# Layer 1 of a graph network in one block, and its transposed edge counts made in layer 0

## The chip, the cores and the metric

The kernel runs on one core of a Trainium2 chip. The metric is device time of one execution in microseconds (us). A core has five engines with a queue of instructions each: TensorE (PE; its weight loads are PEld), VectorE (DVE), ScalarE (ACT), GpSimd (POOL), and SyncE (SP), whose queue issues all transfers (DMAs) here. They meet at semaphores only. SBUF is the memory of 128 partitions the engines work on, PSUM the eight banks that TensorE writes, DRAM what lies outside.

## What is computed

Two layers over a graph of 1250 nodes with 512 features and 41,250 directed edges. Layer 0 is a graph network and a linear attention, then causal attention of 8 heads and a soft mixture of 8 experts. Layer 1, cut to what matters:

```python
xn = layernorm(x)
# graph part: deg counts a node's out-edges and one loop; A[row, col] counts edges
agg = segment_sum((deg**-0.5)[row] * (deg**-0.5)[col] * xn[col], row)
g = relu(agg @ weight)
# mix part: 8 heads of 64 features, 32 slices
m = (xn @ W_in + b_in) by heads
q, k, v = softmax(m @ Wq, over slices), softmax(m @ Wk, over nodes), m @ Wv
kv = sum over nodes of k * v                 # 32 x 64 for each head
x = x + g + concat(q @ kv) @ W_out + b_out
x = x + mixture(layernorm(x))                # top 2 of 8 experts
```

## The kernel before

The nodes lie in T = 10 tiles of P = 125 rows, the features in KC = 4 pieces of 128. `c.x` holds x, `c.adj` the counts of edges [source row, tile, destination], 6.25 MB, made first and kept in SBUF. The graph product of layer 0 needs the counts as they are, that of layer 1 needs them turned.

Work is written as stages, each a block of one program for each engine. Between blocks all engines meet, and `c.recycle()` adds a barrier and clears the semaphores. Inside a block the order of each engine is written by hand, and waits name semaphores.

Two forms of matrix product are used. Plain fp32 is one matmul, which the profile records twice. A split product (`split_product`, L1856) takes both factors as a high part in a rounded type (fp32r) and the remainder in the same type, and adds three matmuls: high x high, high x low, low x high. The split costs one ScalarE copy (high) and one VectorE or GpSimd subtraction (low). Counts are small whole numbers and need no split, so a graph product (`counted_sum`, L895) is two matmuls a tile of counts. `by_counts` (L906) loads one value into a register of TensorE and branches between an exact and a rounded form of the graph product.

The stages that the change touches, in order of time:

- `stage_linear_quotients` (L842), layer 0: four plain products a tile on TensorE, quotients on VectorE, additions to x on GpSimd; one split of the next weights.
- `stage_project` (L1337): six small loads of gains, then the first weights; ScalarE splits these after four of its twelve evictions; GpSimd takes the low part; VectorE makes both halves of the turned x.
- `stage_heads` (L1513): causal attention, with nothing on the queue. Its inputs lie in `home` and in `c.x`, whose content was stored in DRAM (`kept_x`).
- The output weights of the attention are loaded in a block of their own (`tiles_on_tensor` with no tiles, L434), then the output product runs.
- `stage_experts` (L1868), for both mixtures: for each expert a hidden product, Gelu, an output product, and x updated by VectorE tile by tile (L2127).
- `layer1` (L2422): `stage_layernorm` (L355) takes moments, normalises and turns x; `stage_turn_counts` (L1155) turns the counts by 100 transpositions of 125 x 125 in 30 groups into four staging buffers and from there by DMA, two for a group (112 and 13 rows), into `rev`; `stage_split_product` (L1113) makes the plain product u = xn @ weight scaled by deg and splits it; `stage_graph_product` (L1207) multiplies the turned counts by u, Relu, and adds to x. `stage_l1_mix` (L2328) then runs block after block: input product, keys, queries and values (L2224), key softmax, turned keys, pair sums and query softmax (L2276), queries turned, queries by pair sums, the output product with W_out, each result added to x and its moments taken (L2154).
- `finish` (L2465) stores x in one piece of two issues.

What sets the order around the change: the staging of the counts is a ring of four buffers, so a copy waits for the landing of what was put in its buffer four groups ago (L1185, L1194); the groups share eight PSUM banks:

```python
                act.wait_ge(made, g + 1)
                if g >= 4:
                    act.wait_ge(placed[g % 4], 32 * (g // 4))
```

## Time and profile before

| | us |
|---|---|
| median of three runs (lowest, highest) | 1882.81 (1879.58, 1884.5) |
| the profiled execution | 1884.03 |
| its span, first to last instruction | 1882.3 |
| TensorE busy | 1646.2 (87%) |
| VectorE, ScalarE, GpSimd busy | 884.3, 565.0, 383.0 |
| mean granted TensorE clock, share of full speed | 0.938 |

The profile is of one execution. A row of the timeline gives start, duration, engine, line, operation, output and inputs, and in brackets the idle time before it with what ended it. A row by line gives the busy sum and the mean of one in ns. Busy is no proof of need: an engine may be busy beside the one that sets the end. Records of matmuls overlap a little, so a sum over many is used rather than the duration of one.

### The profile page before, as it was taken

The numbers are of one execution on the slowest core, as the hardware profiler recorded it, in microseconds if no ns is written. First come the engines' busy times: TensorE is split into PE (matmuls) and PEld (weight loads), VectorE is DVE, ScalarE is ACT, GpSimd is POOL, SyncE is SP. The second block draws the span as 40 slices with busy tenths as digits, with TensorE's granted clock in tenths as the row PEclk, the third lists the DMA queues.
The fourth block names the chain that finished last, engine by engine and source line by source line (L and its number), as shares of the span: only waits on it lengthen the run. The fifth ranks groups of instructions, "written<-read, shape, count | busy, mean of one in ns | idle before, by whom it ended". The sixth has DMA issues, their size and how long they took to land. (4 is left out here: it accounts for less than half of the span.)

```text
span 1882.3 us, 22071 instructions
## 1 busy us (share of the span) xinstructions
PE 1646.2 (87%) x7350; PEld 1290.1 (69%) x7350; DVE 884.3 (47%) x1650; ACT 565.0 (30%) x1109; POOL 383.0 (20%) x408
## 2 busy tenths in 40 slices
PE   3778899699999979789988999998668988799997
PEld 2334777599997757567766498897536564578896
DVE  8888555633132452555553145444312155645443
ACT  5720322111110034355454142331220041433231
POOL 6997000311110023312221121120000000212110
PEclk9999899899999979699999899999679999899998
DMA  2132300100000030000000330100320000211001
GB/s 62 31 56 38 100 1 1 46 23 23 28 0 1 1 122 0 1 1 1 1 1 20 78 92 23 45 1 14 102 65 1 28 1 1 74 39 37 30 1 55
DMA packets 72509, 58.69 MB, mean 31 GB/s; under 512 B 42691, under 2 KB 54853, under 8 KB 72407
## 3 DMA queue, kind: packets, MB, share of 16 engines
q1 hardware_dynamic: 72407, 57.33, 10.9%
q8 instruction: 64, 1.05, 0.2%
q14 instruction: 38, 0.31, 0.1%
HBM read 39.70 MB, written 5.12 MB: 24 GB/s over the span
## 5 line engine op out<-in xcount | busy, mean ns | idle before, releaser
L1860 PE MATMUL ps<-mix_split,mix_hid 128*125 128x512 f32 x960 | 228.6, 398 | 4.1 <-DVE mix_coef L2102 4.1
L1860 PE MATMUL ps<-mix_y,mix_split 128*128 128x416 f32 (+1 forms) x1152 | 221.6, 352 | 1.3 <-ACT mix_nat L2036 1.3
L1860 PEld LDWEIGHTS ps<-mix_y,mix_split 128*128 128x128 f32 x1152 | 215.8, 188 | 5.3 <-ACT mix_nat L2036 1.6
L1860 PEld LDWEIGHTS ps<-mix_split,mix_hid 128*125 128x125 f32 x960 | 179.6, 187 | 48.3 <-DVE mix_coef L2102 4.2
L1860 PE MATMUL ps<-graph_w,graph_xt 128*125 128x512 f32 x720 | 176.0, 402 | 18.7 <-issue 14.2
L1860 PEld LDWEIGHTS ps<-graph_w,graph_xt 128*125 128x125 f32 x720 | 135.4, 189 | 53.1 <-issue 14.4
L2127 DVE SCALAR_TENSOR_TENSOR x<-ps,mix_coef,x 125x512 f32<-125x512 f32 x160 | 119.9, 751 | 89.5 <-PE ps L1860 89.3
L238 POOL TENSOR_SCALAR local_hot<-iota,lcol 125x125 bf16<-125x125 int16 x228 | 154.5, 698 | 17.9 <-POOLq L125 17.9
L255 DVE TENSOR_SCALAR code_hot<-iota,gcol 125x500 bf16<-125x500 int16 x450 | 145.2, 395 | 21.2 <-PE ps L282 20.2
L1929 POOL TENSOR_TENSOR mix_split<-mix_raw,mix_split 128x1024 fp32r<-128x1024 f32 x32 | 77.0, 2426 | 348.2 <-ACT mix_split L2016 348.2
L1666 PE MATMUL ps<-attention_probs,attention_v 125*128 125x250 f32 (+3 forms) x352 | 132.9, 461 | 0.5
L282 PE MATMUL ps<-code_hot,local_hot 125*125 125x500 bf16 x450 | 116.9, 403 | 5.0 <-DVE code_hot L255 4.2
L1719 ACT ACTIVATE attention_probs<-ps 125x250 f32<-125x250 f32 (+3 forms) x176 | 74.3, 432 | 100.8 <-PE ps L1652 56.2
L282 PEld LDWEIGHTS ps<-code_hot,local_hot 125*125 x450 | 60.9, 135 | 60.7 <-issue 24.3
L1651 PE MATMUL ps<-attention_ops 128*125 128x250 f32 (+3 forms) x176 | 99.5, 566 | 2.3 <-issue 1.4
L1776 DVE TENSOR_REDUCE small<-ps 125x1 f32<-125x512 f32 (+3 forms) x144 | 73.0, 548 | 54.6 <-PE ps L1624 32.9
L902 PE MATMUL ps<-adj,graph_u 125*128 125x416 f32 (+1 forms) x480 | 92.1, 352 | 0.0
L902 PEld LDWEIGHTS ps<-adj,graph_u 125*128 125x128 f32 x480 | 90.2, 188 | 0.9
L1860 PE MATMUL ps<-attention_weights,attention_xt 128*125 128x512 f32 x360 | 86.3, 402 | 4.7 <-POOL attention_weights L1387 4.7
L1860 PE MATMUL ps<-graph_xt,graph_w 128*128 128x416 f32 (+1 forms) x432 | 85.2, 357 | 2.2 <-issue 2.2
L1860 PEld LDWEIGHTS ps<-graph_xt,graph_w 128*128 128x128 f32 x432 | 82.5, 191 | 3.7 <-issue 2.4
L1860 PEld LDWEIGHTS ps<-attention_weights,attention_xt 128*125 128x125 f32 x360 | 68.1, 189 | 22.7 <-POOL attention_weights L1387 5.0
(358 smaller groups left out, 2311.3 us busy)
## 6 DMA issues: line engine op xcount, KB each, us to landing
mix_raw<-in_L_ffn_W SPq DMA_DIRECT2D x16, 512.0 KB
mix_raw<-in_L_ffn_w SPq DMA_DIRECT2D x16, 512.0 KB, 5.3
adj<-counts SPq DMA_DIRECT2D x25, 218.8 KB
layer_rev<-layer_scratch SPq DMA_DIRECT2D x20, 218.8 KB
first_nat<-in_L_gnn_Ws_neigh SPq DMA_DIRECT2D x3, 1024.0 KB
first_nat<-in_L_gnn_Ws_self SPq DMA_DIRECT2D x3, 1024.0 KB
x<-in_x SPq DMA_DIRECT2D x1, 2240.0 KB
kept_x<-x SPq DMA_DIRECT2D x1, 2240.0 KB
```

Of the source, the lines that this page charges most:

```text
L238: nc.gpsimd.tensor_scalar(m.local_hot[:, k, :], m.iota[:, 0:P], m.lcol[:, k:k + 1], None, ALU.is_equal).then_inc(local_pool, 2 if k % SHAR ...
L255: nc.vector.tensor_scalar(m.code_hot[:, j, :], m.iota[:], m.gcol[:, bass.ds(r + j, 1)], float(-W * w), ALU.subtract, ALU.is_equal).then_in ...
L282: nc.tensor.matmul(out, m.local_hot[:, bass.ds(r + j, 1), :], m.code_hot[:, j, :], start=False, stop=False).then_inc(used, 1)
L902: ins = nc.tensor.matmul(ps, as_type(l), as_type(r), start=(k == 0), stop=(k == len(pairs) - 1))
L1651: nc.tensor.matmul(out, o[:, 1, j * P:j * P + P], o[:, 0, s0 - odd:s0 + w], start=True, stop=False)
L1666: nc.tensor.matmul(c.ps[:, 3 + (3 * h + q) % 2, s0 - i0 * P:s0 - i0 * P + w], m.v[0:P, j, 192 * (h // 2) + 64 * (h % 2):192 * (h // 2) + 6 ...
L1719: nc.scalar.activation(m.probs[:, at % 4, 0:w], c.ps[0:P, at % 3, w % 2:w % 2 + w], ACT.Exp).then_inc(exped, 1)
L1776: nc.vector.tensor_reduce(m.peaks[:, i, PIECES[k][1]:PIECES[k][1] + 1], c.ps[0:P, bank("piece", h, k), 0:w], AX.X, ALU.max).then_inc(maxed, 1)
L1860: ins = nc.tensor.matmul(ps, l, r, start=(k == 0), stop=(k == len(pairs) - 1))
L1929: nc.gpsimd.tensor_tensor(m.split[:, par, 1, half], m.raw[:, par, half], m.split[:, par, 0, half].bitcast(F32), ALU.subtract).then_inc(spl ...
L2127: nc.vector.scalar_tensor_tensor(x, c.ps[0:P, 3 + at % 5, :], m.coef[:, t, e:e + 1], x, ALU.mult, ALU.add).then_inc(eo_out, 1)
```

## The change

- The counts are turned in `stage_linear_quotients`: three groups after each tile of its products, through two PSUM banks (the quotients keep six of the eight), evicted by ScalarE into four staging buffers, and put by two DMAs a group into a DRAM tensor `turned_counts`. `stage_heads` loads them back over `c.adj`.
- `stage_project` issues the first weights ahead of the small loads, and ScalarE splits them before its evictions.
- The attention's output weights are loaded in `stage_heads`, into `c.x`, once the last pair of heads is turned.
- In the first mixture the last expert also takes the moments of x (L351) after each tile's update. In the second it stores x in four pieces.
- Layer 1 up to its mixture is one block, `stage_layer1`, with seven PSUM banks in one written order (`L1_SLOT`) and the eighth for the pair sums. The input product and the graph product's own factor u are split products. Queries and values are taken two heads' pairs to a bank. The key softmax's division moves to the product of pair sums and W_out. The graph product runs with turned keys, pair sums, and that product between its tiles, and with the query softmax on VectorE and ScalarE beside it. The output is one product of turned queries, 2 matmuls a tile in place of 4, and the product of queries and pair sums is gone. GpSimd adds the output bias to x.
- `stage_turn_counts`, `stage_split_product`, `stage_graph_product`, `stage_l1_mix` with its stages, `tiles_on_tensor` with its helpers, `memsets` and `finish` go.

The diff, cut to its core. Its removed stages stand above.

```diff
-def stage_linear_quotients(c, g):
...
+def stage_linear_quotients(c, g, turned_counts):
...
+    PAIRS_OF_BANKS, PER_TILE = 3, 3
+    banks = [c.ps[0:P, 2 * k:2 * k + 2, 0:260].rearrange("p h (a q) -> p h a q", a=2) for k in range(PAIRS_OF_BANKS)]
+    adj = c.adj[0:P].bitcast(F32)
+    tiles = [(i, t0, n) for i in range(T) for t0, n in QUERIES]
+    staged = g.other[0:P]
+    uses = [(len(tiles) + 3 - k) // 4 for k in range(4)]
...
+        @block.sync
+        def _(sp):
+            for g_, (i, t0, n) in enumerate(tiles):
+                sp.wait_ge(evicted, g_ + 1)
+                for rows in SPANS:
+                    sp.dma_start(turned_counts[rows, i, t0 * P:(t0 + n) * P], staged[rows, g_ % 4, 0:n * P]).then_inc(placed[g_ % 4], 16)
+            for k in range(4):
+                sp.wait_ge(placed[k], 32 * uses[k])
...
+            def turn(g_):
+                i, t0, n = tiles[g_]
+                if g_ >= 2:
+                    pe.wait_ge(evicted, g_ - 1)
+                for k in range(n):
+                    ins = nc.tensor.transpose(c.ps[0:P, 6 + g_ % 2, k * P:(k + 1) * P], adj[:, t0 + k, P * i:P * i + P],
+                                              c.ident[0:P, 0:P])
+                ins.then_inc(turned, 1)
...
             for t in range(T):
...
+                if t >= PAIRS_OF_BANKS:
+                    pe.wait_ge(quotient, t - PAIRS_OF_BANKS + 1)
                 for p in range(4):
...
+                for g_ in range(PER_TILE * t, PER_TILE * t + PER_TILE):
+                    turn(g_)
...
+            for g_, (i, t0, n) in enumerate(tiles):
+                act.wait_ge(turned, g_ + 1)
+                if g_ >= 4:
+                    act.wait_ge(placed[g_ % 4], 32 * (g_ // 4))
+                nc.scalar.activation(staged[:, g_ % 4, 0:n * P], c.ps[0:P, 6 + g_ % 2, 0:n * P], ACT.Copy).then_inc(evicted, 1)
...
-def stage_turn_counts(c, rev, staged):
...
-            for to, of in gain_loads:
-                sp.dma_start(to, of).then_inc(loaded_gains, 16)
...
                 if z == 0:
+                    for to, of in gain_loads:
+                        sp.dma_start(to, of).then_inc(loaded_gains, 16)
                     for span in SPANS:
                         sp.dma_start(kept[span], c.x[span]).then_inc(stored, 16)
             sp.wait_ge(loaded_w, 48)
...
+            split_weights(0)
             for i, (t0, n, k) in enumerate(groups):
-                if i == 4:
-                    split_weights(0)
...
+        @block.sync
+        def _(sp):
+            for span in SPANS:
+                sp.dma_start(c.adj[span].bitcast(F32), turned_counts[span]).then_inc(counts_back, 16)
+            sp.wait_ge(turned, 6 * PAIRS)
+            sp.dma_start(c.x[:, 0:KC, :], wo.rearrange("(k p) n -> p k n", p=128)).then_inc(loaded_wo, 16)
+            sp.wait_ge(counts_back, 32)
+            sp.wait_ge(loaded_wo, 16)
         def rows(h):
             return slice(64 * (h % 2), 64 * (h % 2) + 64)
...
+            for t0, n in STORES if store is not None else ():
+                sp.wait_ge(eo_out, eo_before(EXPERTS - 1) + t0 + n)
+                for rows in SPANS:
+                    sp.dma_start(store[rows, t0:t0 + n], c.x[rows, t0:t0 + n]).then_inc(stored, 16)
+            if store is not None:
+                sp.wait_ge(stored, 32 * len(STORES))
...
+                    if e == EXPERTS - 1 and store is None:
+                        v.wait_ge(eo_out, at + 1)
+                        take_moments(c, v, t, moments)
...
+class LayerOne:
...
+def stage_layer1(c, m, a):
...
+            sp.dma_start(m.raw[:, 0], a["L1_mix_W_in"].rearrange("(k p) n -> p k n", p=128)).then_inc(loaded_in, 16)
+            sp.dma_start(m.raw[:, 1], a["L1_gnn_weight"].rearrange("(k p) n -> p k n", p=128)).then_inc(loaded_w, 16)
+            sp.dma_start(m.b_out[:], a["L1_mix_b_out"].partition_broadcast(P)).then_inc(loaded_b, 16)
+            sp.dma_start(m.b_in[:], column(a["L1_mix_b_in"])).then_inc(loaded_small, 16)
...
+                    sp.dma_start(m.wk[rows, k, 64 * k + 32 * h:64 * k + 32 * h + 32], a["L1_mix_Wk"]).then_inc(loaded_small, 16)
...
+            sp.wait_ge(loaded_out, 16)
+            sp.wait_ge(loaded_small, 9 * 16)
...
+            nc.gpsimd.memset(m.wk[:], 0.0).then_inc(cleared, 1)
+            nc.gpsimd.memset(m.wqv[:], 0.0).then_inc(cleared, 1)
+            for z in range(2):
+                pool.wait_ge(split_high, z + 1)
+                nc.gpsimd.tensor_tensor(m.w[:, z, 1], m.raw[:, z], m.w[:, z, 0].bitcast(F32), ALU.subtract).then_inc(split_low, 1)
+            pool.wait_ge(loaded_b, 16)
+            for t in range(T):
+                pool.wait_ge(normal, t + 1)
+                x = c.x[0:P, t, :]
+                nc.gpsimd.tensor_tensor(x, x, m.b_out[:], ALU.add).then_inc(biased, 1)
...
+            def aggregate(t, exact):
...
+                    pe.wait_ge(u_low, T)
+                own = [(c.ident_r[:, 0:P], m.u[0:P, part, t, :]) for part in range(2)]
+                counted_sum(nc, c.ps[0:P, bank("agg", t), :], [c.adj[0:P, j, t * P:t * P + P] for j in range(T)],
+                            [[m.u[0:P, part, j, :] for j in range(T)] for part in range(2)], False, exact, own).then_inc(agg_made, 1)
+            def turn_keys(t):
+                wait_for_slot("kn", t)
+                pe.wait_ge(key_exp, 2)
+                for g in range(2):
+                    ins = nc.tensor.transpose(c.ps[0:P, bank("kn", t), 128 * g:128 * g + 128], m.k[:, g, t * P:t * P + P], c.ident[:, :])
+                ins.then_inc(kn_made, 1)
...
+            def add_pairs(t):
+                pe.wait_ge(kn_out, t + 1)
+                for p in range(KC):
+                    ins = nc.tensor.matmul(c.ps[:, 7, 64 * p:64 * p + 64], m.v[0:P, t, 128 * p:128 * p + 128],
+                                           m.kn[0:P, t, 64 * p:64 * p + 64], start=(t == 0 and p == 0),
+                                           stop=(t == T - 1 and p == KC - 1))
+                if t == T - 1:
+                    ins.then_inc(kv_done, 1)
...
+            def mix_weights(g):
+                wait_for_slot("mixed", g)
+                if g == 0:
+                    pe.wait_ge(kv_out, 4)
+                    pe.wait_ge(loaded_out, 16)
+                for p in (2 * g, 2 * g + 1):
+                    ins = nc.tensor.matmul(c.ps[:, bank("mixed", g), :], m.kv[:, p, :], m.w_out[:, p, :], start=(p % 2 == 0),
+                                           stop=(p % 2 == 1))
+                ins.then_inc(mixed_made, 1)
...
+            for i, (t0, n, k) in enumerate(GROUPS):
...
+            pe.wait_ge(split_low, 1)
+            for i, (k, c0, n) in enumerate(IN_TILES):
+                wait_for_slot("in", i)
+                pe.wait_ge(low, KC * min(3, (c0 + n + 4 * P - 1) // (4 * P)))
+                split_product(nc, c.ps[:, bank("in", i), 0:n],
+                              [[m.w[:, 0, part, j, 128 * k:128 * k + 128] for part in range(2)] for j in range(KC)],
+                              [[m.xt[:, part, j, c0:c0 + n] for part in range(2)] for j in range(KC)]).then_inc(in_made, 1)
+            pe.wait_ge(split_low, 2)
+            for t in range(T):
+                wait_for_slot("u", t)
+                split_product(nc, c.ps[0:P, bank("u", t), :], [[m.xt[:, part, j, t * P:t * P + P] for part in range(2)] for j in range(KC)],
+                              [[m.w[:, 1, part, j, :] for part in range(2)] for j in range(KC)]).then_inc(u_made, 1)
...
+            for i, (t, j) in enumerate(PAIR_TILES):
+                wait_for_slot("pair", i)
+                for h in range(2):
+                    ins = nc.tensor.matmul(c.ps[0:P, bank("pair", i), 192 * h:192 * h + 192], m.xm[:, 2 * j + h, t * P:t * P + P],
+                                           m.wqv[:, :], start=True, stop=True)
+                ins.then_inc(pair_made, 1)
+            def program(exact):
+                for t in range(T):
+                    aggregate(t, exact)
+                    if t < T // 2:
+                        for j in (2 * t, 2 * t + 1):
+                            turn_keys(j)
+                            if j >= 2:
+                                add_pairs(j - 2)
+                    if t == T // 2:
+                        add_pairs(T - 2)
+                        add_pairs(T - 1)
+                    if t == T // 2 + 1:
+                        mix_weights(0)
+                        mix_weights(1)
+            by_counts(c, pe, program)
+            for i, (g, t0, n) in enumerate(BACK_TILES):
+                wait_for_slot("back", i)
+                if i == 0:
+                    pe.wait_ge(query_step, 5)
+                for j in range(n):
+                    ins = nc.tensor.transpose(c.ps[:, bank("back", i), j * P:(j + 1) * P], m.q[0:P, t0 + j, 128 * g:128 * g + 128],
+                                              c.ident[0:P, 0:P])
+                ins.then_inc(back_made, 1)
+            pe.wait_ge(mixed_out, 2)
+            for t in range(T):
+                wait_for_slot("out", t)
+                pe.wait_ge(back_out, 2 * (min(t // 4, 2) + 1))
+                for g in range(2):
+                    ins = nc.tensor.matmul(c.ps[0:P, bank("out", t), :], m.qt[:, g, t * P:t * P + P], m.mixed[:, g, :], start=(g == 0),
+                                           stop=(g == 1))
+                ins.then_inc(out_made, 1)
...
+            act.wait_ge(shifted, 1)
+            nc.scalar.activation(root, root, ACT.Sqrt).then_inc(rooted, 1)
+            split_weights(0)
+            for i, (t0, n, k) in enumerate(GROUPS):
+                act.wait_ge(turned, i + 1)
+                nc.scalar.activation(m.xt[:, 0, k, t0 * P:(t0 + n) * P], c.ps[:, bank("turn", i), 0:n * P], ACT.Copy).then_inc(high, 1)
+            split_weights(1)
...
+            act.wait_ge(split_low, 2)
+            act.wait_ge(biased, T)
...
+            for i in range(0, len(PAIR_TILES), 2):
+                take_pair(i)
+                if i == 12:
+                    for g in range(2):
+                        act.wait_ge(peaked, 2)
+                        nc.scalar.activation(m.k[:, g, :], m.k[:, g, :], ACT.Exp, bias=minus[:, g:g + 1],
+                                             accum_out=total[:, g:g + 1]).then_inc(key_exp, 1)
+            for t in range(T):
+                take_positive(t)
+                if t == 0:
+                    act.wait_ge(query_step, 2)
+                    nc.scalar.activation(m.q[:], m.q[:], ACT.Exp).then_inc(query_exp, 1)
...
+                if t == T // 2:
+                    act.wait_ge(kv_done, 1)
+                    act.wait_ge(cleared, 3)
...
+                if t == T // 2 + 1:
+                    act.wait_ge(totalled, 1)
+                    for g in range(2):
+                        act.wait_ge(mixed_made, g + 1)
+                        nc.scalar.activation(m.mixed[:, g, :], c.ps[:, bank("mixed", g), :], ACT.Copy, scale=part[:, g:g + 1]).then_inc(mixed_out, 1)
...
+            link, moments = chain(v, query_step), chain(v, aggregated)
...
+            def add_value(t):
+                v.wait_ge(positive, t + 1)
+                x = c.x[0:P, t, :]
+                nc.vector.tensor_tensor(x, x, m.value[:, t % 2, :], ALU.add).then_inc(added, 1)
...
+                nc.vector.scalar_tensor_tensor(m.u[0:P, 1, t, :], c.ps[0:P, bank("u", t), :], scale[:, t:t + 1],
+                                               m.u[0:P, 0, t, :].bitcast(F32), ALU.mult, ALU.subtract).then_inc(u_low, 1)
...
+            v.wait_ge(key_out, len(KEY_TILES))
+            nc.vector.tensor_reduce(peak, m.k[:], AX.X, ALU.max).then_inc(peaked, 1)
+            v.wait_ge(peaked, 1)
+            nc.vector.tensor_scalar(minus, peak, -1.0, None, ALU.mult).then_inc(peaked, 1)
...
+            v.wait_ge(vector_pair, len(PAIR_TILES) // 2)
+            v.wait_ge(scalar_pair, len(PAIR_TILES) // 2)
+            link(nc.vector.tensor_reduce(r[:, 0, :], heads, AX.X, ALU.max))
+            link(nc.vector.tensor_tensor(heads, heads, wide(r[:, 0, :]), ALU.subtract))
+            v.wait_ge(key_exp, 2)
+            nc.vector.reciprocal(part, total).then_inc(totalled, 1)
+            v.wait_ge(biased, T)
+            add_value(0)
+            v.wait_ge(query_exp, 1)
+            link(nc.vector.tensor_reduce(r[:, 1, :], heads, AX.X, ALU.add))
             link(nc.vector.reciprocal(r[:, 2, :], r[:, 1, :]))
-            link(nc.vector.tensor_tensor(g, g, wide(r[:, 2, :]), ALU.mult))
...
+                nc.vector.tensor_tensor(x, x, c.ps[0:P, bank("out", t), :], ALU.add).then_inc(summed, 1)
+                v.wait_ge(summed, t + 1)
+                take_moments(c, v, t, moments)
...
```

## Rows read from the trace of the kernel before

**Rows 1.** Stretches: us; busy of PE, PEld, DVE, ACT, POOL; PEclk, DMA share, GB/s.

```profile
1313.00:1331.80 18.80, 7.05 (x40) 6.82 (x40) 11.75 (x32) 7.11 (x14) 0.51 (x2) 0.64 0.17 56
1331.80:1378.80 47.00, 22.67 (x100) 17.78 (x101) 8.86 (x15) 7.78 (x15) 0.00 (x0) 0.58 0.46 134
1378.80:1422.30 43.50, 36.92 (x80) 15.82 (x80) 6.92 (x10) 13.19 (x20) 0.00 (x0) 0.93 0.10 27
1422.30:1478.80 56.50, 53.87 (x220) 42.61 (x220) 14.43 (x20) 0.00 (x0) 0.53 (x1) 0.95 0.00 1
1478.80:1515.30 36.50, 35.51 (x96) 18.79 (x96) 3.91 (x6) 3.66 (x6) 0.00 (x0) 0.95 0.11 36
...
1572.30:1610.10 37.80, 34.57 (x80) 14.94 (x80) 22.54 (x40) 0.00 (x0) 0.00 (x0) 1.00 0.00 1
```

**Rows 2.** Prices of matmuls: the timeline of an expert, and two groups by line.

```profile
1242.42 14.07 PE L1860 MATMUL ps<-mix_split,mix_hid 128*125 128x512 f32 x60
1256.33 13.83 PE L1860 MATMUL ps<-mix_y,mix_split 128*128 128x418 f32 x72
...
L2241 PE MATMUL ps<-layer_wqv,layer_big 128*125 128x192 f32 x80 | 13.8, 329 | 3.1 <-PEq L83 1.5 <-ACT layer_nat L2256 1.3 <-DVE layer_nat L2273 0.3
L668 PE MATMUL ps<-graph_vo,graph_tmp 125*128 125x132 f32 x80 | 10.7, 276 | 0.0
```

**Rows 3.** Turning the counts: the queue's issues, the line that issues, a wait, the copies.

```profile
1333.22 43.42 SPq L1202 DMA_DIRECT2D layer_rev<-layer_scratch  x60
...
L1202 SPq DMA_DIRECT2D layer_rev<-layer_scratch x60: 523/786/1298, 1333.2 to 1375.8; - x60
...
DVE layer_scratch L1195 <- DMA layer_rev<-layer_scratch: 31.0, 13, 4.1
...
L1195 DVE COPY layer_scratch<-ps 125x500 f32<-125x500 f32 (+1 forms) x15 | 8.9, 592 | 37.7 <-DMA layer_rev<-layer_scratch 31.0 <-PE ps L1174 6.7
```

**Rows 4.** The timeline at the stage of quotients and at the next stage's start.

```profile
323.91 11.53 PE L860 MATMUL ps<-graph_kv,graph_qt 128*125 128x130 f32 x80 [2.77 <-PEq L598]
...
343.58 7.97 DVE L1067 RECIPROCAL first_nat<-first_nat 128x1250 f32<-128x1250 f32 x1 [4.97 <-PEq L83]
```

**Rows 5.** The timeline's last row: the store's two issues.

```profile
1870.60 0.97 SPq L2476 DMA_DIRECT2D out<-x  x2
```

**Rows 6.** One group of matmuls of the heads' stage, by line.

```profile
L1666 PE MATMUL ps<-attention_probs,attention_v 125*128 125x250 f32 (+3 forms) x352 | 132.9, 461 | 0.5
```

**Rows 7.** The timeline of the projection's first weights.

```profile
673.13 1.90 ACT L1431 ACTIVATE attention_weights<-attention_raw 128x2048 fp32r<-128x2048 f32 x1
...
675.12 4.50 POOL L1387 TENSOR_TENSOR attention_weights<-attention_raw,attention_weights 128x2048 fp32r<-128x2048 f32 x1 [10.32 <-ACT attention_weights L1431]
...
675.73 4.17 DVE L1496 CAST attention_xt<-attention_passing 128x500 fp32r<-128x500 f32 x1 [1.26 <-ACT attention_passing L1449]
```

**Rows 8.** The timeline at the attention's output weights.

```profile
1031.06 0.37 SPq L446 DMA_DIRECT2D ffn_wo<-in_L_ffn_Wo  x1
...
1036.78 36.51 PE L2201 MATMUL ps<-attention_home,ffn_wo 128*128 128x418 f32 x96 [10.22 <-PEq L438]
```

**Rows 9.** Updates and moments of x: the timeline, and one group by line.

```profile
1299.51 0.74 DVE L2127 SCALAR_TENSOR_TENSOR x<-ps,mix_coef,x 125x512 f32<-125x512 f32 x1
...
1609.09 0.18 DVE L352 BATCH_NORM_AGGREGATE small<-small 125x2 f32<-125x6 f32 x1
...
1613.89 6.99 PE L395 MATMUL ps<-ident,mix_nat 125*128 125x125 f32 x40 [7.01 <-DVE mix_nat L424]
...
L351 DVE BATCH_NORM_STATS2 small<-x 125x6 f32<-125x512 f32 x20 | 13.9, 695 | 0.7
```

**Rows 10.** The timeline of TensorE at the start of the graph product.

```profile
1422.33 1.22 PE L902 MATMUL ps<-layer_u,ident_r 125*125 125x512 f32 x2 [6.59 <-issue]
...
1423.34 6.88 PE L902 MATMUL ps<-layer_u,layer_rev 125*125 125x512 f32 x20
...
1430.52 4.81 PE L902 MATMUL ps<-layer_u,layer_rev 125*125 125x512 f32 x20
```

560 lines of the change are left out of this document (219 added, 341 removed).

## The prediction, made before the changed kernel ran

> **What bounds the kernel now.** I read the page's busy shares and slices first, then a table of stretches over layer 1, then the timeline wherever a stretch begins or ends. TensorE is busy 87% of the span, so the questions are where it is idle, and where it pays a higher price than elsewhere. The stretches cut layer 1 up to its mixture, 1313.0 to 1610.1: normalising, turning the counts, the graph product's own factor, the graph product, the input product, then (not shown) keys to the product of queries and pair sums, and the output product [rows 1]. In the second, TensorE is busy 22.7 of 47 us: the counts go through a staging buffer to a turned copy. The third is 36.9 us of plain fp32, 80 records, two to a matmul of 512 columns, 0.92 us for each of 40. The last costs 34.6 for 40, 0.86 each. A split product does the same with three matmuls at 14.07/60 = 0.23 us each, or at 13.83/72 = 0.19 where the moving side has 416 columns [rows 2]: 0.70 instead of 0.92, 0.58 instead of 0.74.
>
> The counts' stretch is held by transfers: the copying engines wait for the landing of what was staged four tiles before (VectorE 31.0 us, the longest 4.1), and the queue issues for 43.4 us from 1333.2, two issues a tile, 1.45 us a tile [rows 3]. The counts take 45.6 us from first issue to the next stretch, wherever they are turned, unless something as long lies beside them.
>
> **The counts, turned early.** The 30 tiles move to the stage of quotients, with the same four buffers and two issues a tile, but to DRAM instead of SBUF, and ScalarE alone evicts. That stage starts its first product at 323.9, the next one its first vector work at 343.6 [rows 4]. ScalarE's evictions (30 at most 0.6, the copies of rows 3), 100 transpositions of 0.23 (23 us, rows 1) and the quotients fit under the transfers, and so do two PSUM banks (turn 0.9, evict 0.6 and two handovers against 2.9 us for two tiles). With the weights' split ahead of it on ScalarE the first issue is at about 326.9; at the old cadence the stage ends at 326.9 + 45.6 = 372.5: **+28.9**. The new destination is what no row shows. Below: the queue's shortest issue, 0.52 [rows 3], twice for 30 tiles, and a last landing, 31.4 + 2: +17. Above: for each of 7.5 rounds of four tiles another landing as long as the longest wait, 4.1: +60. I take the old cadence, since buffers, bytes per row and issues are the same; the nearest row to a write into DRAM, the final store, moves 2,500 KB in 11.7 us with all its latency [rows 5], 214 KB/us, above the 168 of 244 KB in 1.45 us.
>
> The Trainium skill, "DMA: Bandwidth & Descriptors", section "Anatomy of one DMA" (of GpSimd's queue), puts most of a DMA's fixed 2.0 us into the write receipt and calls HBM the heaviest target, which speaks against this move (rival 1). Its fit, 2.0 us plus bytes at 436 GB/s, would alone allow an estimated 2.6 us a tile with four in flight, less than the old cadence.
>
> Reading the counts back (6.25 MB) sits on the queue in the heads' stage, where it had nothing to do; one group of matmuls of that stage is 132.9 us long [rows 6] against 45.6: 0. Without that cover it would cost up to 46.
>
> **Projection.** The first weights go ahead of the six small loads and ScalarE splits them before its evictions, not after four. Now its split ends at 675.0 and GpSimd's half at 679.6, when TensorE can start; VectorE's cast at 675.7 takes 4.17 while GpSimd works [rows 7]. Afterwards the split waits for the gains, landed about 669.2 (each issued 0.4 later than now), GpSimd ends near 675.7, and the first group's cast, held until then, is followed by four groups of 1.05: 680.0. **+0.3**, between -2 and +2.
>
> **Output weights of the attention.** The block that only loads them goes: from its issue at 1031.1 to the first matmul at 1036.8 [rows 8], **-5.7**. The load moves behind the last turned pair on the heads' queue, during the sixth of eight heads: 0.
>
> **Layer 1.** Moments of x are taken in the last expert of the first mixture: 0.75 + 0.70 + 0.18 and gaps, 1.72 us a tile against TensorE's 1.40. From 1299.5 VectorE ends at 1316.7; five banks absorb the lag of 3 us. The second mixture shows what follows moments: first transposition at 1613.9, 4.6 us after the last moment [rows 9], so 1321.3 here. From there TensorE's path is:
> - Transpositions 7.0 (rows 1) to 1328.3. The input weights, issued at 1317.6, land within 5.7 (rows 8), then 1.9 and 4.5 of splitting (rows 7): 1329.7 is the start of the input product.
> - Input product: 144 x 0.192 = 27.7, and 2.1 for a slow start: 1359.5. After a gap 20 matmuls take 6.88 us, the next 20 take 4.81 [rows 10]: hence 2.1.
> - Own factor: 120 x 0.2345 = 28.1: 1387.6. Its weights' split and ten bias additions on GpSimd lie beside the input product; one pass each of ScalarE and VectorE per 2.8 us of TensorE is light.
> - Keys: 12 matmuls of 35.51/48 = 0.74 (rows 1), 8.9. Queries and values: 40 products, 13.8 (rows 2), now two to a bank, evicted by two engines: 1410.3. The keys' exponential falls where the next tiles have free banks.
> - The branch on large counts: TensorE idles 6.59 before the graph product [rows 10]; I give 4.5 to register and jump, the rest was a block's boundary, and 2.1 to the slow start: 1416.9. Between 0 and 6.6 for the branch.
> - Graph product: 53.87 - 2.1 = 51.8 (rows 1). Among it 20 transpositions of 0.176 = 3.5, pair sums 40 matmuls of 64 columns, 10.7 as those of 132 (rows 2) or half if columns count, output weights through the pair sums 4 x 0.86 = 3.5: 1486.4. The query softmax lies under it, on VectorE; before, nothing covered it.
> - Queries turned, 3.5; output 20 x 0.86 = 17.3 in place of 40: 1507.2. Sum, moments and handovers behind the last, 1.9: 1509.1.
>
> Now the last moment ends at 1609.3 [rows 9]. **-100.2**, between -108 and -88.
>
> **The end.** The store's issue is at 1870.6 and the span ends at 1882.3 [rows 5]. In four pieces some 750 KB are left at 1869.2 and the last 250 KB are issued at 1870.4; at 214 to 250 KB/us, with landing, about 1874.5: **-7.8**, between -9 and -6.
>
> Sum: 28.9 + 0.3 - 5.7 - 100.2 - 7.8 = -84.5 against the profiled execution's 1884.0 (span 1882.3): 1799.5. That execution lies 1.2 above the median of the three, 1882.8, so **1798** for a median.
>
> **Rivals.**
> 1. *DRAM lands later.* Every round of four tiles ends later by what the landing grows. For: the copying engines wait for landings already. Against: the store's rate. With 1 to 2 us a round, +7 to +15: 1806 to 1813. This is what the Trainium skill's rule on the receipt, above, would do.
> 2. *The queue was the limit, and issues faster.* At 0.52 an issue, -12: 1786. For: issues take 0.52 to 1.30, median 0.79 [rows 3]. Against: nothing says that an address in DRAM is quicker.
> 3. *Layer 1's chain stalls.* ScalarE has Relu, key turns and pair sums in one order; if each of ten graph tiles waits 1 us for it, or the first weights land late beside the second: +10, 1808. Against: a graph tile gives ScalarE 5.1 us for 0.7 + 2 x 0.4.
> 4. *Slower than before.* Place: the quotient stage, which nothing covers. It grows by 30c - 16.7 for a cadence c, the rest saves 113.4: break-even at 4.34 us a tile, a landing of 17 us a round. At 5 us a tile the time is 1902. For it speaks that nothing covers the stage; against, the store's rate.
> 5. *Not hidden after all.* If reading the counts back delayed the heads by its length: 1844. Nothing in that stage needs the queue or the counts.
>
> **How the numbers follow.** Forecast 0.55, rival 1 0.17, rival 2 0.10, rival 3 0.12, rival 4 0.02, rival 5 0.02, unnamed 0.02. The low end, 1783, holds rival 2 and the good end of layer 1; the high end, 1815, rivals 1 and 3. A measurement of this kernel can tell about 0.3%, 5.6 us, from no change. All but rival 4 and part of the unnamed lie far below it: faster 0.96, same 0.01, slower 0.03.
>
> **What would show it.** The quotient stage lasts about 48 us with ScalarE waiting for DMA; the input product follows the transpositions within 2 us; from there to the last output matmul TensorE idles under 10 us, most of it once, at the branch; the output product takes 17 us; the last issue of the store lies 3 to 5 us before the end. It is wrong if the quotient stage is outside 36 to 62 us, if TensorE waits for ScalarE in graph tile after graph tile, or if the heads are longer.

## The result and the profile after

| | before | after |
|---|---|---|
| median of four runs, us (lowest, highest) | 1882.23 (1879.58, 1884.5) | 1766.77 (1764.82, 1769.91) |
| span of the profiled execution | 1882.3 | 1765.1 |
| mean granted TensorE clock | 0.938 | 0.961 |

The ratio is 0.9389, interval 0.937 to 0.9407: faster by 115 us. The forecast was 1798 with a range of 1783 to 1815: the direction is right, the time lies 16 us below the range. By the two traces the span falls by 117.2 us:

| stretch | forecast | measured |
|---|---|---|
| quotients with the counts turned | +28.9 | +14.3 |
| graph layers of layer 0 (+1.9), with what lies ahead of the quotients (-0.3) | 0 | +1.6 |
| projection | +0.3 | +0.1 |
| heads | 0 | -2.2 |
| output weights of the attention | -5.7 | -5.7 |
| layer 1 up to its mixture, moments included | -100.2 | -116.0 |
| second mixture | 0 | -0.7 |
| the end | -7.8 | -8.6 |

First the quotient stage. The rows are its stretch in the table of stretches, the queue's issues there and TensorE's first product in the next stage (timeline), and two groups by line.

```profile
323.60:357.54 33.94, 26.06 (x180) 23.48 (x180) 11.26 (x40) 17.12 (x31) 17.13 (x11) 0.90 0.60 185
...
327.16 27.62 SPq L762 DMA_DIRECT2D turned_counts<-graph_other  x60
...
357.54 7.97 DVE L998 RECIPROCAL first_nat<-first_nat 128x1250 f32<-128x1250 f32 x1 [5.39 <-PEq L83]
...
364.46 7.82 PE L1672 MATMUL ps<-graph_w,graph_xt 128*125 128x512 f32 x22 [11.94 <-issue]
...
L774 PE MATMUL ps<-ident,adj 125*125 125x125 f32 x100 | 16.9, 302 | 2.9 <-ACT graph_other L797 2.8
...
L797 ACT ACTIVATE graph_other<-ps 125x500 f32<-125x500 f32 x20 | 11.4, 586 | 9.9 <-PE ps L774 6.0 <-DMA turned_counts<-graph_other 3.8
```

The 60 issues take 27.6 us in place of 43.4 [rows 3]: 0.92 us a tile, not 1.45. The next stage's vector work starts at 357.5, before at 343.6 [rows 4]. The last line shows ScalarE's waits, and they are short and mixed, some for TensorE and some for a landing. What set the old pace, and what sets this one, experiments 1 to 5 ask.

Now layer 1, the same view as [rows 1]: turning x, input product, own factor, keys, queries and values, graph product with what lies among it, turned queries, output product.

```profile
1328.10:1336.20 8.10, 7.02 (x41) 6.26 (x41) 6.98 (x15) 6.63 (x14) 4.58 (x1) 0.73 0.63 208
1336.20:1363.74 27.54, 27.54 (x145) 27.19 (x146) 1.86 (x5) 8.70 (x13) 17.06 (x11) 1.00 0.00 1
1363.74:1391.78 28.04, 28.04 (x122) 22.25 (x120) 6.77 (x9) 6.81 (x10) 0.00 (x0) 1.00 0.00 1
1391.78:1400.17 8.39, 8.39 (x25) 4.54 (x24) 3.65 (x6) 0.69 (x1) 0.00 (x0) 1.00 0.39 126
1400.17:1414.42 14.25, 13.17 (x82) 12.89 (x80) 9.46 (x23) 8.88 (x25) 0.53 (x1) 1.00 0.01 2
1414.42:1480.20 65.78, 65.78 (x328) 53.49 (x329) 18.16 (x15) 14.97 (x32) 0.00 (x0) 1.00 0.00 1
1480.20:1482.34 2.14, 2.14 (x21) 2.13 (x20) 0.69 (x1) 1.93 (x4) 0.00 (x0) 1.00 0.00 0
1482.34:1499.67 17.33, 17.33 (x42) 7.31 (x40) 14.09 (x27) 1.21 (x4) 0.00 (x0) 1.00 0.00 0
```

PE's busy time is the length of the stretch in all but two of them, and PEclk is 1.00 from the input product on, where it was 0.58 to 0.95 in the first five stretches of [rows 1]. The branch, the timeline of TensorE:

```profile
1414.42 0.70 PE L833 MATMUL ps<-layer_u,ident_r 125*125 125x512 f32 x2 [1.08 <-DVE layer_v L2409]
1414.95 4.80 PE L833 MATMUL ps<-layer_u,adj 125*125 125x512 f32 x20
...
1425.31 1.00 PE L2218 MATMUL ps<-layer_kn,layer_v 125*128 125x64 f32 x8
...
1506.08 4.09 PE L395 MATMUL ps<-ident,mix_nat 125*128 125x125 f32 x19 [6.40 <-DVE mix_nat L424]
```

It idles 1.08 us there, not 6.59, and the first twenty matmuls take 4.80 us, not 6.88 [rows 10]. The second mixture's transpositions begin at 1506.1 instead of 1613.9 [rows 9].

The places that came out as forecast: the output weights' product and the store, by the timeline.

```profile
1044.86 1.73 PE L2013 MATMUL ps<-attention_home,x 128*128 128x418 f32 x2 [4.56 <-PEq L83]
...
1753.41 9.21 SPq L1731 DMA_DIRECT2D out<-x  x8
...
1760.93 0.75 DVE L1948 SCALAR_TENSOR_TENSOR x<-ps,mix_coef,x 125x512 f32<-125x512 f32 x1 [0.65 <-PE ps L1672]
```

GpSimd's last division ends at 1043.65, so the product follows it by 1.2 us where it took 6.9 [rows 8]. From the start of the last update of x to the end there are 4.2 us, before 12.7.

### The profile page after: what moved, and what is told of

Its sections match the earlier page's. It is cut to its first block and busy times, and to the rows that moved or that the text cites. A ratio compares the mean times of both kernels' runs of the same rounds, so it can differ in the third digit from the quotient of the medians.

```text
span 1765.1 us, 22043 instructions
## 1 busy us (share of the span) xinstructions
PE 1590.5 (90%) x7422; PEld 1283.8 (73%) x7422; DVE 858.8 (49%) x1593; ACT 574.7 (33%) x1108; POOL 404.3 (23%) x420
## 5 line engine op out<-in xcount | busy, mean ns | idle before, releaser
L1672 PE MATMUL ps<-graph_w,graph_xt 128*125 128x512 f32 x720 | 177.3, 405 | 16.4 <-issue 11.9
L1672 PEld LDWEIGHTS ps<-graph_w,graph_xt 128*125 128x125 f32 x720 | 136.4, 191 | 51.2 <-issue 12.1
L238 POOL TENSOR_SCALAR local_hot<-iota,lcol 125x125 bf16<-125x125 int16 x228 | 153.6, 694 | 17.7 <-POOLq L125 17.7
```

Source lines behind the costliest of these rows:

```text
L238: nc.gpsimd.tensor_scalar(m.local_hot[:, k, :], m.iota[:, 0:P], m.lcol[:, k:k + 1], None, ALU.is_equal).then_inc(local_pool, 2 if k % SHAR ...
L1672: ins = nc.tensor.matmul(ps, l, r, start=(k == 0), stop=(k == len(pairs) - 1))
```

## The experiments

Fifteen kernels ran, all timed against the kernel before. The first five ask what sets the pace of the counts, the next three what the branch costs.

**1. Only the destination.** In the kernel before:

```diff
-            stage_turn_counts(c, rev, c.scratch[0:P])
+            stage_turn_counts(c, placed, c.scratch[0:P])   # placed: DRAM
-            stage_split_product(..., [weight(...)] + heads)
+            stage_split_product(..., [(rev, placed) by rows] + [weight(...)] + heads)
```

> The kernel before, with one edit: the counts' stage in layer 1 writes the turned tiles to DRAM instead of to SBUF, and the next stage (the graph product's own factor) loads them back beside its products. Theory A, the destination sets the pace: the cadence falls from 1.45 us a tile to 0.9 or less, two issues a tile at 0.46 each as in the kernel after; the stage, 47.0 us before, lasts 28 to 32, and the time falls by some 15 us unless the reading back (6.25 MB, about 25 us at the 250 GB/s of the quotient stage) reaches past the 39 us of the next stage. Theory B, the arrangement sets it (there two engines evict and nothing else runs, here ScalarE alone among quotients): the cadence stays at 1.4 to 1.5 and the time is the same.

Ratio 0.9912 (0.9887 to 0.9937): 1865.4 us, 16.2 less than the kernel before in the same call. 

**2. Half the issues.** In the kernel before, one transfer of 125 rows for a tile:

```diff
-                for rows in SPANS:
-                    sp.dma_start(rev[rows, i, ...], staged[rows, g % 4, ...])
+                sp.dma_start(rev[0:P, i, ...], staged[0:P, g % 4, ...])
```

> The kernel before, with one edit: each turned tile goes into SBUF in one transfer of 125 rows in place of one of 112 and one of 13. Theory A, the queue's issues were the pace (two at 0.72): the cadence falls from 1.45 to 0.7 to 0.8 us a tile and the stage from 47 to about 27 us. Theory B, the transfer into SBUF itself is the pace, and an issue takes long because the engines behind it are full: the cadence stays at 1.3 to 1.5, an issue now takes twice as long, and the time is the same.

Ratio 1.006 (1.0044 to 1.0077), 1893.3 us.

**3 and 4. Twice the transfers.** Each row in two halves, four transfers a tile, into SBUF and to DRAM:

```diff
                 for rows in SPANS:
-                    sp.dma_start(rev[rows, i, t0*P : (t0+n)*P], staged[rows, g % 4, 0 : n*P])
+                    for a, z in ((0, half), (half, n*P)):
+                        sp.dma_start(rev[rows, i, t0*P+a : t0*P+z], staged[rows, g % 4, a : z])
```

> The kernel before, with every turned tile moved into SBUF in four transfers in place of two: the same bytes, each row in two halves (1,000 bytes in place of 2,000). Theory A, the pace into SBUF is set by the number of row pieces and of issues: the cadence goes from 1.45 to 2.6 to 2.9 us a tile and the stage from 47 to 80 to 90 us. Theory B, it is set by the bytes: the cadence stays at 1.4 to 1.6 and the issues fall to 0.36 to 0.4 us. Theory C, the queue takes at least 0.45 us for an issue, as it did to DRAM: 1.8 us a tile.

> The kernel with the counts' stage writing to DRAM, with every row in two halves: four transfers a tile. At 0.45 us for an issue the queue alone makes it 1.8 us a tile, against 0.9. Theory A, issues are the limit to DRAM: 1.7 to 1.9, and the issues stay at 0.43 to 0.47. Theory B, row pieces or landings are: issues grow beyond 0.55 and the cadence beyond 2.2. Theory C, bytes are: 0.9 to 1.1.

Ratios 1.0239 (1.0223 to 1.0254) and 1.0049 (1.0031 to 1.0067). The queue's issues of the four, in this order, by the timeline (start, length, count).

```profile
1331.94 26.85 SPq L1202 DMA_DIRECT2D placed_counts<-layer_scratch  x60
```
```profile
1332.90 50.38 SPq L1201 DMA_DIRECT2D layer_rev<-layer_scratch  x30
```
```profile
1333.13 87.73 SPq L1204 DMA_DIRECT2D layer_rev<-layer_scratch  x120
```
```profile
1332.62 53.01 SPq L1204 DMA_DIRECT2D placed_counts<-layer_scratch  x120
```

Into SBUF a tile takes 1.45 us, with halves 2.92, with half the issues 1.68. To DRAM it takes 0.90, with halves 1.77. So the destination alone changes the pace by a factor of 1.6, and theory A of experiment 1 holds. Bytes don't set it: the same bytes in twice the transfers take twice as long to either side.

What does set it is seen in the order of single events. The timeline of the kernel before shows one tile's copy and the queue's issues, two for a tile; below it stands the same for experiment 2, one for a tile.

```profile
1346.85 0.42 DVE L1195 COPY layer_scratch<-ps 125x250 f32<-125x250 f32 x1 [2.34 <-DMA layer_rev<-layer_scratch]
...
1348.21 1.36 SPq L1202 DMA_DIRECT2D layer_rev<-layer_scratch  x2
...
1349.62 1.36 SPq L1202 DMA_DIRECT2D layer_rev<-layer_scratch  x2
```
```profile
1346.81 0.68 DVE L1195 COPY layer_scratch<-ps 125x500 f32<-125x500 f32 x1 [2.52 <-DMA layer_rev<-layer_scratch]
...
1347.52 0.70 SPq L1201 DMA_DIRECT2D layer_rev<-layer_scratch  x1
```

In the kernel before, the tile copied by 1347.27 is issued at 1349.62, 2.35 us later, 0.05 us behind the end of the issues ahead of it. From the second tile on it is so with every tile: the queue pauses 0.04 to 0.06 us between tiles, and but for three of the 29 its pace is 1.40 us, for a tile of 500 columns and for one of 250. So the queue's own issues were the limit of that stage, and the landings that the copying engines waited for had slack. In experiment 2 it is the other way round: an issue follows its copy by 0.03 us, the copy waited for a landing, and the queue stands idle 1.1 us between tiles, in the median. The limit had moved. Neither theory of experiment 2 holds as it stands: the issues were the pace, as in A, but the cadence didn't fall, because one transfer of 125 rows lands more slowly.

The issues by the view of their lines (shortest, median, longest in ns) for experiments 2 and 3, and the DMA view over 15 us (packets, MB, share of the DMA engines' time in use) for the kernel before, experiments 1, 2, 3 and 4:

```profile
L1201 SPq DMA_DIRECT2D layer_rev<-layer_scratch x30: 697/697/1349, 1332.9 to 1382.6; - x30
L1204 SPq DMA_DIRECT2D layer_rev<-layer_scratch x120: 557/692/1046, 1333.1 to 1420.1; - x120
```
```profile
q1 hardware_dynamic: 1640, 2.27, 51.2%
```
```profile
q1 hardware_dynamic: 2669, 3.60, 79.6%
```
```profile
q1 hardware_dynamic: 1064, 1.74, 32.6%
```
```profile
q1 hardware_dynamic: 1551, 1.01, 24.7%
```
```profile
q1 hardware_dynamic: 2699, 1.80, 43.4%
```

An issue into SBUF takes 0.79 us in the median of the kernel before (0.52 of 112 rows, 0.79 of 13), 0.70 with 125 rows and 0.69 with halves; to DRAM 0.39 and with halves 0.38. So it grows neither with the rows (13 take longer than 112) nor with the bytes; the destination makes the difference, and a tile costs what its issues cost. Full DMA engines aren't the reason: with halves they are in use 24.7% of the time in place of 51.2, and a packet keeps one busy for 38 ns in place of 75 (the share times 16 engines times 15 us, over the packets), yet the issues are as long. One transfer of 125 rows is slower to land with the engines in use for 32.6%, as if 5 of the 16 worked; no run varied the number of rows further. Why an issue into SBUF takes more of the queue's time than one to DRAM, no run shows.

The Trainium skill, "DMA: Bandwidth & Descriptors", section "Where 436 GB/s comes from", has the fabric's 435 GB/s bind between SBUF and SBUF and the lower 358 of HBM where DRAM is one end. The runs go the other way in this kernel: 144 GB/s (6.25 MB in 43.4 us) against 233 (in 26.9 us), and neither is near its figure.

**5. No transfers of the counts.** In the kernel after:

```diff
-                    sp.dma_start(turned_counts[rows, i, ...], staged[rows, g_ % 4, ...])
-                    act.wait_ge(placed[g_ % 4], 32 * (g_ // 4))
-                sp.dma_start(c.adj[span], turned_counts[span])
```

> The kernel after, without the transfers of the turned counts (neither written to DRAM nor read back; the graph product of layer 1 then sums over the counts as they stand, so the output is another). Theory A, TensorE and ScalarE handing two banks to and fro are already the pace there: the quotient stage, 33.9 us from its first product to the next stage's first vector work, loses only the last landing, 3 to 4 us, and the cadence stays at 2.3 to 2.5 us for three tiles. Theory B, the writes hold it (ScalarE waited 6.8 us for them): three tiles take 1.6 to 1.9 us and the stage loses 9 to 12 us. Theory C, on the heads: if the reading back costs or gives them anything, their stage differs from 256.7 us by more than 1.

1762.9 us, 3.9 less than the kernel after; ratio 0.9368 (0.9352 to 0.9383). ScalarE by the timeline, two rounds of three tiles:

```profile
340.75 1.54 ACT L790 ACTIVATE graph_other<-ps 125x500 f32<-125x500 f32 x3 [0.95 <-PE ps L770]
...
343.24 1.54 ACT L790 ACTIVATE graph_other<-ps 125x500 f32<-125x500 f32 x3 [0.95 <-PE ps L770]
...
353.77 7.97 DVE L991 RECIPROCAL first_nat<-first_nat 128x1250 f32<-128x1250 f32 x1 [2.32 <-PEq L83]
```

Three tiles take 2.49 us with no transfer at all, as they do with them (334.81, 337.30 and 339.79 are the starts in the kernel after). Theory A holds for the cadence: TensorE and ScalarE handing over two banks have the stage, the transfers follow. The queue is nearly as full, 0.84 us a tile or 2.5 for three. The stage loses 4.8 us: 2.2 behind ScalarE's last eviction and 2.6 ahead of it, which theory A left out; in the kernel after one issue at 345 us took 1.48 us, the longest of the 60, and the next evictions waited for it. On theory C: from the last load of weights of the graph layers to the first load of the mixture's weights it is 543.3 us, with the reading back 543.8. Executions of the other versions of the kernel after, which differ in nothing here, lie between 540.7 and 546.5, so the heads' -2.2 of the table above is within what one execution differs from another. The graph layers' +1.9 isn't: from their first vector work to the projection's first load it is 317.7 to 317.9 us in every version of the kernel before and 318.8 to 319.9 in the versions of the kernel after that leave the graph layers alone. About 1 us of it lies ahead of their first product (6.9 to 7.3 against 5.9 to 6.2 us); the cause isn't shown.

**6 and 7. The branch**, left out before and after:

```diff
-            by_counts(c, pe, program)
+            program(False)
```

> The kernel before, with one edit: the graph product of layer 1 without the branch on large counts. In the kernel after the branch cost 1.1 us at most, where I had given it 4.5 and 2.1 for a slow start. Theory A, the 6.6 us of idle TensorE before that product were the block's boundary: 5.5 to 6.6 us of them stay without the branch, the first twenty matmuls still take about 2 us longer than the next twenty, and the time is the same within 2 us. Theory B, the branch cost them there: the idle time falls below 3 us and the whole time by 4 to 6.

> The kernel after, with one edit: its graph product of layer 1 without the branch on large counts. In the kernel before, taking that branch away removed 4.2 of 6.6 us of TensorE's idle time. Theory A: in the kernel after TensorE still has work in hand when its sequencer comes to the branch, so the branch costs at most the 1.1 us that TensorE is idle there: the time falls by 0 to 1.5 us. Theory B, it costs 4 us wherever it stands, and the trace's 1.1 us hides it in another place: the time falls by 4 or more.

**8. A longer idle time** ahead of the graph product of the kernel after:

```diff
+            pool.wait_ge(cleared, 3)       # GpSimd, behind its last clearing
+            nc.gpsimd.memset(m.past_kv[:], 0.0), then m.past_kv[:, 0:4 * D]
+            pe.wait_ge(cleared, 5)
             by_counts(c, pe, program)
```

> The kernel after, with TensorE held before its graph product of layer 1 by two more clearings of unused memory on GpSimd (5,632 elements a row; 512 took 0.53 us, so some 5.9 us, and TensorE idle for 5.5 to 6.5 us more). Theory A, an idle time of this length costs TensorE its clock as well: its next twenty matmuls take 5.8 to 6.9 us instead of 4.8 and the time grows by 1 to 2 us more than the idle time does, 7 to 8 in all. Theory B, the clock stays full: 4.8 us for these twenty, and the growth equals the idle time.

Before without the branch: 1874.5 us, 7.1 less than with it, ratio 0.996 (0.9946 to 0.9974). After without it: 1765.6, 1.2 less than with it, which the runs can't tell from nothing. With the idle time: 1775.4, 8.6 more (its four runs spread over 9 us, 1772.6 to 1781.7; ratio 0.9449, 0.9426 to 0.9472). Without the branch after: ratio 0.9386 (0.937 to 0.9401). TensorE's timeline in the first, then GpSimd's and TensorE's in the last, with two stretches of it:

```profile
1419.20 1.19 PE L902 MATMUL ps<-layer_u,ident_r 125*125 125x512 f32 x2 [2.43 <-PEq L1116]
1420.18 5.81 PE L902 MATMUL ps<-layer_u,layer_rev 125*125 125x512 f32 x20
```
```profile
1412.69 1.80 POOL L2172 MEMSET layer_past_kv<- 128x2048 f32 x1
...
1418.86 1.19 PE L833 MATMUL ps<-layer_u,ident_r 125*125 125x512 f32 x2 [9.95 <-issue]
1419.84 6.51 PE L833 MATMUL ps<-layer_u,adj 125*125 125x512 f32 x20
...
1427.09 4.77 PE L833 MATMUL ps<-layer_u,adj 125*125 125x512 f32 x20
...
1418.86:1422.00 3.14, 3.14 (x8) 2.44 (x9) 0.00 (x0) 0.00 (x0) 0.00 (x0) 0.50 0.02 5
1426.20:1433.00 6.80, 6.80 (x39) 5.80 (x38) 4.28 (x4) 4.42 (x6) 0.00 (x0) 1.00 0.00 0
```

Without its branch the kernel before idles 2.43 us and not 6.59: the branch was 4.2 of it, theory B, against my expectation. The first twenty matmuls take 5.81 in place of 6.88, which is 1.1 more. The rest of the 7.1 us, 1.8, lies in other stages, and no run shows why. In experiment 8 the last clearing ends at 1414.49 and the first matmul starts at 1418.86: 4.4 us again. In the kernel after, with queries and values still in TensorE's hands when its sequencer reaches the branch, it is 1.1 at most. So the branch costs 4.2 to 4.4 us where TensorE meets it empty-handed and at most 1.1 where it doesn't. That the clock falls with it is theory A of experiment 8: after 9.95 us of idle time it is at 0.50 (1.2 GHz), then at 1.00; the first twenty matmuls take 6.51 us, the next 4.77, and layer 1 is 11.1 us longer in the trace, of which 8.9 are idle and 2.2 the clock. The idle time was longer than expected by just that branch.

**9. Plain products.** In layer 1 of the kernel after:

```diff
-                split_product(nc, ps, [[m.w high, m.w low] ...], [[m.xt high, m.xt low] ...])
+                nc.tensor.matmul(ps, m.w as fp32, m.xt as fp32)    # 4 pieces, input product and own factor
```

> The kernel after, with the input product and the own factor of layer 1 as one fp32 matmul each in place of three split ones; the splitting on the other engines still runs, on exact values. Theory A, all of layer 1's gain from splitting is TensorE's own time: 48 x (0.74 - 0.575) = 7.9 and 40 x (0.92 - 0.703) = 8.7, the time grows by 16.6 (14 to 19). Theory B, TensorE is held in that stretch by the other engines, so that faster products gave little: it grows by less than 10.

1779.7 us, 12.9 more; ratio 0.9467 (0.9449 to 0.9484).

```profile
1336.80:1370.48 33.68, 33.67 (x96) 18.22 (x97) 1.90 (x6) 8.71 (x13) 16.76 (x11) 1.00 0.00 0
1370.48:1404.82 34.34, 34.34 (x82) 15.04 (x81) 6.75 (x9) 6.79 (x10) 0.00 (x0) 1.00 0.00 1
```

The input product takes 33.7 in place of 27.5, the own factor 34.3 in place of 28.0. It is TensorE's own time, theory A in kind, but 12.5 and not 16.6, below its range of 14 to 19: at full clock a plain matmul of 512 columns is 0.86 us and one of 416 is 0.70. The 0.92 and 0.74 of [rows 1] that I compared with come from stretches with a granted clock of 0.93 and 0.95.

**10. The old order of the last two products**, pair sums by queries first:

```diff
-                    mix_weights(0), mix_weights(1)               # 4 matmuls of 512
+            for (p, c0, n) in IN_TILES: matmul(ps, m.kv[:, p], m.qt[:, p // 2, c0:c0 + n])   # 12 of 416
-                for g in range(2): matmul(ps, m.qt[:, g, tile], m.mixed[:, g])
+                for p in range(KC): matmul(ps, attn[:, p, tile], m.w_out[:, p])
```

> The kernel after, with the order of layer 1's last two products as it was before: first pair sums by queries (12 matmuls of 416 columns), then that by the output weights (40 of 512), in place of pair sums by output weights (4) and queries by that (20). The pair sums are used as they lie, not turned, so the output is another one; times are those of the same shapes. Theory A, it is matmul time alone: 12 x 0.74 + 20 x 0.86 - 4 x 0.86 = +22.6, with handovers +22 to +26. Theory B, evictions between the two products hold TensorE as well: +30 or more.

1790.9 us, 24.1 more; ratio 0.9521 (0.9505 to 0.9537). Theory A, inside 22 to 26: this part of the change is worth a fifth of the whole.

**11. No interleaving.** In the kernel after:

```diff
                 for t in range(T):
                     aggregate(t, exact)
-                    (key tiles, pair sums and mixed weights between the tiles)
+            (the same, behind the last tile)
```

> The kernel after, with the ten key transpositions, the pair sums and their product with the output weights taken out from among the tiles of layer 1's graph product and put behind its last one. TensorE's work is the same. Theory A, interleaving saves only the handovers: the first key tile's eviction (0.4), that of the pair sums (eight small copies, about 2 us) and of the mixed weights (0.7) lie bare, and the time grows by 2 to 5 us. Theory B, it saves a handover per tile (ten times 0.4 to 0.8 for each turned tile, in which TensorE has nothing else): 8 us or more.

1768.4 us, ratio 0.9394 (0.937 to 0.9418), not told apart from the kernel after by the runs; in the trace layer 1 is 183.0 us from its first load to the next stage's, against 178.9: +4.1, theory A. The handover that stands out is that of the pair sums, eight small copies on ScalarE, and it costs twice. TensorE's timeline and the stretch:

```profile
1479.25 5.17 PE L2229 MATMUL ps<-layer_w_out,layer_kv 128*128 128x512 f32 x8 [1.79 <-issue]
...
1479.25:1484.25 5.00, 5.00 (x8) 2.19 (x9) 0.00 (x0) 0.69 (x1) 0.00 (x0) 0.70 0.00 0
```

It waits 1.79 us, then its clock is 0.70 and the mixed weights take 5.17 us in place of 3.60.

**12 to 15. Towards a faster version.** The 11.9 us ahead of the graph layers' first product hold a landing, a boundary and the same branch. Moved: the wait for the landing (12), ten products in front of the branch (13), both (14), and with 13 the projection's first split ahead of its wait for the gains (15):

```diff
-            for k in range(4):                          # 12: end of the quotient stage's queue
-                sp.wait_ge(placed[k], 32 * uses[k])
+            for k in range(4):                          # 12: next stage, before the first write of u
+                act.wait_ge(g.placed[k], 32 * g.uses[k])
...
+            neighbours(0)                               # 13
             by_counts(c, pe, program)
...
+            split_weights(0)                            # 15
             act.wait_ge(loaded_gains, 16 * len(gain_loads))
             act.wait_ge(consts, 3)
-            split_weights(0)
```

> The kernel after, with the wait for the last four rounds of turned counts moved from the end of the quotient stage into the next stage, ahead of ScalarE's first write over the staging buffer. Theory A: what lies between ScalarE's last eviction (its end at 353.8) and the next stage (357.5) is that landing, so the next stage starts 3 to 3.5 us earlier and the time falls by as much. Theory B: the boundary itself takes these 3 us and nothing is gained.

> The kernel after, with one edit in the stage of layer 0's graph layers: its first ten split products, which are the same on both sides of the branch on large counts, stand before the branch and not in it. TensorE idles 11.9 us before them now, 5 of it the previous stage's last landing and 7 after the stage has begun. Theory A, from the run without the branch in layer 1 (4.2 of 6.6 us gone): the branch costs 4 to 5 us only when TensorE meets it with nothing in hand; here the first product starts 2 to 3 us after the stage does, the branch hides under 28 us of products, and the time falls by 4 to 5 us. Theory B, the branch costs its 4 us behind the products too, since it is the loading of the code behind it: nothing is gained.

> The kernel after with both edits, the late wait and the products before the branch. If both theories A hold and the two don't overlap: 7 to 9 us less than the kernel after, 1758 to 1760. If one of them only uncovers the other (the first products then wait for the split of their weights or for a bank): 4 to 5 less.

> The kernel after with ten products before the branch of the graph layers, and with ScalarE's split of the projection's first weights ahead of its wait for the six small loads. The weights were issued first and should have landed at about 682.3; the split began at 683.9 when the last gain had landed. Theory A: the split, GpSimd's half (4.6 us) and the vector operation that is held behind it all come 1.5 us earlier, and the projection's first product starts 16 us after its stage in place of 17.5. Theory B, the weights land no earlier than the gains: nothing. Against the version without this edit the time is 0 to 1.5 us less, which the runs can hardly tell; the trace decides.

| | us | ratio to before (interval) |
|---|---|---|
| kernel after | 1766.8 | 0.9389 (0.937 to 0.9407) |
| 12, late wait | 1767.4 | 0.9385 (0.937 to 0.9399) |
| 13, products before the branch | 1759.5 | 0.9347 (0.9332 to 0.9361) |
| 14, both | 1760.6 | 0.9352 (0.9339 to 0.9365) |
| 15, 13 and the split | 1758.5 | 0.935 (0.9336 to 0.9363) |

The start of the graph layers in 12 and in 13, and GpSimd's half of the weights' split in the kernel after and in 15:

```profile
356.29 7.97 DVE L1001 RECIPROCAL first_nat<-first_nat 128x1250 f32<-128x1250 f32 x1 [3.78 <-PEq L83]
...
363.56 11.63 PE L1675 MATMUL ps<-graph_w,graph_xt 128*125 128x512 f32 x41 [10.56 <-issue]
```
```profile
356.96 7.97 DVE L1000 RECIPROCAL first_nat<-first_nat 128x1250 f32<-128x1250 f32 x1 [5.52 <-PEq L83]
356.96 18.33 PE L1674 MATMUL ps<-graph_w,graph_xt 128*125 128x512 f32 x66 [5.01 <-PEq L83]
```
```profile
685.85 4.60 POOL L1190 TENSOR_TENSOR attention_weights<-attention_raw,attention_weights 128x2048 fp32r<-128x2048 f32 x1 [5.19 <-ACT attention_weights L1234]
```
```profile
677.24 5.60 POOL L1192 TENSOR_TENSOR attention_weights<-attention_raw,attention_weights 128x2048 fp32r<-128x2048 f32 x1 [4.20 <-ACT attention_weights L1236]
```

Products before the branch are worth 7.3 us, more than the 4 to 5 expected: they start with the stage, so the whole 6.9 us between its start and theirs is gone. Version 13 beats both kernels: its interval ends just below where that of the kernel after begins. 14 and 15 aren't told apart from it. The late wait brings 1.6 us in the trace and nothing in the runs: of the 3.7 us between ScalarE's last eviction and the next stage, which I had put down to the landing, 2.1 stay. About 1.0 of these is the queue issuing its last transfers, 1.1 the boundary behind them. In 15 the split starts 5.65 us after its stage instead of 6.63, but GpSimd then works beside VectorE's normalising and takes 5.60 us instead of 4.60; the product starts 17.5 us after the stage, as without the edit.

## Why the prediction was wrong in size

**Counts, +28.9 against +14.3.** The step that failed is "I take the old cadence, since buffers, bytes per row and issues are the same". The destination differs, and it decides: 1.45 against 0.90 us a tile (experiment 1). Behind it stands a wrong reading, "held by transfers: the copying engines wait for the landing". They did wait, but each tile then lay copied for some 2.3 us until the queue came to it; the queue's issues were the pace, and in the kernel after they take 0.40 us in place of 0.79 in the median. The bounds were +17 and +60, and the truth lies below the lower one, since the queue moved on after 0.46 us to DRAM, sooner than after the shortest issue in the trace of before, 0.52. Rival 2 had the mechanism in full ("the queue was the limit, and issues faster", 0.10), with too small a step; rival 1 had the wrong sign. The rows that spoke for it were there: sixty issues of 0.52 to 1.30 us [rows 3], 40.5 us in sum, leave little room in the 43.4 they last. The store's 214 KB/us I used only to argue that DRAM would not be slower, and the 168 beside it is too high: a third of the tiles has 250 columns and not 500, so the old pace was 144. With 0.92 for 1.45 in my sum (16 us off 45.6) the stage grows by 13. Also wrong: "ScalarE waiting for DMA" as the stage's picture; TensorE and ScalarE set the pace (experiment 5). The stage's 33.9 us lie outside the 36 to 62 that I had named as a sign of being wrong.

**Layer 1, -100.2 against -116.0,** beyond its own bound of -108. The order of events was as told, and the own factor (28.1, measured 28.0), the output product (17.3, 17.3), the start of the input product (8.4 us after that of the transpositions, 8.0) and the tail were right. These terms were too dear, 15.6 us together with the 0.4 just told:
- The branch and the slow start behind it, 4.5 + 2.1, were 1.1 + 0. I read 6.59 us as mostly branch, which experiment 6 bears out (4.2), but carried it to a place where TensorE arrives with work in hand. My bounds, 0 to 6.6, held it; the value taken was at the wrong end. 5.5 us.
- The input product, 29.8 with its slow start: 27.5, at full clock from its first matmul, since TensorE had turned x until 0.6 us earlier. Here as at the branch I charged a gap's price where there was no gap. 2.3 us.
- Twenty transpositions, pair sums and mixed weights among the graph product, 17.7: 14.0, so 3.7 us. Pair sums of 64 columns cost 0.85 a tile, between my two values (1.07 and half of it), and the transpositions 0.11 us each, not 0.176, by a price from a block where they waited for evictions.
- Turned queries 3.5: 2.1, the same wrong price. Keys, queries and values 1.1 less, moments in the last expert 1.2 less.

**The rest** held: projection +0.3 (+0.1), output weights -5.7 (-5.7), the end -7.8 (-8.6), reading the counts back 0 (experiment 5, within 1 us). The graph layers' +1.9, at nothing in my sum, stays open. Rivals 3, 4 and 5 did not come: TensorE waited for no ScalarE tile in the graph product. "TensorE idles under 10 us, most of it once, at the branch" was right: 1.1 us of idle time, all at the branch.

**The range** was too narrow because two errors of 14.6 and 15.8 us went the same way. Either alone would have left the time at its lower edge, near 1783. They have different causes, so that they met is in part bad luck. The first took the destination for indifferent. The second is one habit in several terms: prices read where an engine had just been idle (a slow clock, a wait inside the mean) were carried to a place with no gaps.
